# A decoder layer on one core: six score banks in turn, row-wise work moved from VectorE to ScalarE, feed-forward products one chunk at a time

### What is the reference?

```python
# 1. x1 = layernorm(x + WKV(x) @ Wo.T + bo); WKV has two running sums over the 2048 tokens, 1024 channels
x = _layernorm(x + _L0_attn_ref(...))
# 2. attention to the context: 2048 queries, 1601 keys, one head of width 256
x1, x2 = layernorm(x, g1, b1), layernorm(ctx_768, g2, b2)
q, k, v = x1 @ Wq + bq, x2 @ Wk + bk, x2 @ Wv + bv
attn = softmax(einsum('bqe,bke->bqk', q, k) * 256 ** -0.5)
x = _layernorm(x + (attn @ v) @ Wo + bo)
# 3. feed-forward, 256 -> 1024 -> 256
xq = clip(round(x * 127 / max|x|), -128, 127) * max|x| / 127      # per token
wq = clip(round(w1 / mean|w1|), -1, 1) * mean|w1|                 # ternary
h = silu(depthwise_conv1d(xq @ wq.T) + conv_b)                    # three taps along the tokens
x = _layernorm(x + bit_linear(h, w2))                             # h and w2 quantised the same way
```

### Which lines change?

- The scores of the key chunks 0 to 2, the query products and the w1 products take six banks (5, 0, 1, 2, 3, 4) in one common turn; the scores of the last, 65 wide key chunk go to the free columns of the other weighting bank. A product waits until what stood in its bank six uses ago has been read.
- ScalarE makes the normalised rows of x1 (all chunks) and x2 (chunks 0 to 2), and of x2's quantisation the multiplication with rounding and the scaled high part. VectorE keeps the scales, the subtraction of the rounding constant, and makes the low part (before: GpSimd).
- The high half of a query comes straight from the bank on ScalarE, the low half straight from the bank on VectorE; the float32 copy between is gone.
- The w1 products of chunk 0 stand in tiles 9 to 12, those of chunk 1 in tiles 13 to 16; the ternary weights are made in tiles 4 to 7 and not 8 to 11. The transposed x2 of chunk j is asked for after the tile 4j + 8 and not 4j + 7.

```diff
     for c in range(CT):
         for h in range(2):
-            plan[(TPC * (NCH - 1) + c // 2, 4 * (c % 2) + 2 * h + 1)] = [("hidden", h, c)]
+            plan[(TPC * (h + 2) + 1 + c // 2, 3 + 3 * (c % 2))] = [("hidden", h, c)]
     plan[(NT + 1, 7)] = [("edge", 0, 0)]
-    n, table, used = 0, {}, {bank: 0 for bank in (0, 4, 5)}
-    for spot in sorted(plan):
-        table[spot] = []
-        for use in plan[spot]:
-            bank = (5, 0)[n] if spot[0] < 0 else 4 + n % 2
-            table[spot].append((bank, used[bank], *use))
-            used[bank] += 1
-            n += 1
-    return table
-
-
-USES = bank_uses()
-WHERE = {use[2:]: use[:2] for uses in USES.values() for use in uses}
-USED = {bank: 1 + max(use[1] for uses in USES.values() for use in uses if use[0] == bank) for bank in (0, 4, 5)}
+    return plan
+
+
+SIDE = bank_uses()
+RING = (5, 0, 1, 2, 3, 4)
+
+
+def ring_places():
+
+    order = [use for i in range(2) for use in SIDE[(-1, i)]]
+    for n in range(NT + 2):
+        for q in range(2 * KCH):
+            if n < NT and q < KCH - 1:
+                order.append(("s", n, q))
+            order += SIDE.get((n, q), [])
+    before = {use: order[m - len(RING)] if m >= len(RING) else None for m, use in enumerate(order)}
+    return {use: RING[m % len(RING)] for m, use in enumerate(order)}, before
+
+
+PLACE, BEFORE = ring_places()
...
+        def bank_read(eng, use):
+
+            kind, m, i = use
+            if kind == "s":
+                eng.wait_ge(S["p_out"], KCH * m + i + 1)
+            elif kind == "qk":
+                eng.wait_ge(S["q_lo"], 2 * m + i + 1)
+            elif kind == "hidden":
+                eng.wait_ge(S["hidden_read"], CT * m + i + 1)
+            elif kind == "wmean":
+                eng.wait_ge(S["wmean_read"], 1)
+            else:
+                eng.wait_ge(S["edge_read"], 1)
+
+        def score(n, kc):
+
+            if kc < KCH - 1:
+                return ps[:, PLACE[("s", n, kc)], 0:KEY_CHUNKS[kc][1]]
+            return ps[:, 6 + (n + 1) % 2, C + 1:C + 1 + KEY_CHUNKS[kc][1]]
...
                 turn_p(n)
                 j, t = divmod(n, TPC)
-                if t == TPC - 1:
-                    if j:
-                        turn_xq(j - 1)
-                    if j + 2 < NCH:
-                        turn_z(j + 2)
+                if t == TPC - 1 and j + 2 < NCH:
+                    turn_z(j + 2)
+                if t == 0 and j >= 2:
+                    turn_xq(j - 2)
+            turn_xq(NCH - 2)
...
+                    eng.wait_ge(S["wmean_read"], 1)
                 eng.tensor_scalar(wrnd[:, q], w1raw[:, q], ffs[:, 4:5], RND, ALU.mult, ALU.add).then_inc(S["w_step"], 1)
                 eng.wait_ge(S["w_step"], 2 * i + 1)
                 eng.tensor_scalar(wrnd[:, q], wrnd[:, q], RND, 1.0, ALU.subtract, ALU.min).then_inc(S["w_step"], 1)
@@ -466,11 +487,8 @@
                 if n >= 2:
                     eng.wait_ge(S[f"d_lo{b}"], 16 * (n // 2))
                 eng.tensor_tensor(p16[:, b, 1, 0:TK], p32[:, b], p16[:, b, 0, 0:TK], ALU.subtract).then_inc(S["p_lo"], 1)
-                if j == 2:
+                if j == 1:
                     ternary(t)
-                if j and t == TPC - 1:
-                    eng.wait_ge(S["xq_hi"], j)
-                    eng.tensor_tensor(by_tiles(xqh[:, 1]), xq32, by_tiles(xqh[:, 0]), ALU.subtract).then_inc(S["xq_lo"], 1)
 
...
+                for kind, j, i in SIDE.get(spot, ()):
                     b = j % 2
-                    if kind in ("wmean", "edge"):
-                        continue
-                    if kind == "hidden":
-                        eng.wait_ge(S["taps"], 1)
-                    eng.wait_ge(S[f"bank{bank}_filled"], n + 1)
                     if kind == "qk":
-                        if 2 * j + i >= 2:
-                            eng.wait_ge(S["q_lo"], 2 * j + i - 1)
-                        eng.activation(q64[:, i], ps[:, bank], ACT.Identity, bias=QKB[:, i:i + 1], scale=WS / PS).then_inc(S[f"bank{bank}_read"], 1)
-                        eng.wait_ge(S[f"bank{bank}_read"], n + 1)
+                        src = ps[:, PLACE[(kind, j, i)]]
+                        eng.wait_ge(S["qk_ps"], 2 * j + i + 1)
                         if j >= 2:
                             eng.wait_ge(S["s_ps"], KCH * TPC * (j - 1))
-                        eng.activation(qT[:, b, 2 * i], q64[:, i], ACT.Copy).then_inc(S["q_hi"], 1)
+                        eng.activation(qT[:, b, 2 * i], src, ACT.Identity, bias=QKB[:, i:i + 1]).then_inc(S["q_hi"], 1)
                     elif kind == "hidden":
-
-                        eng.activation(hidden(i, j), ps[:, bank], ACT.Identity, bias=ffc[:, i, 3:4],
+                        eng.wait_ge(S["taps"], 1)
+                        eng.wait_ge(S["hidden_ps"], CT * j + i + 1)
+                        eng.activation(hidden(i, j), ps[:, PLACE[(kind, j, i)]], ACT.Identity, bias=ffc[:, i, 3:4],
                                        scale=ffc[:, i, 1:2]).then_inc(S["a_mid"], 1)
 
+            def x1_rows(j):
+                eng.wait_ge(S["x1_scale"], 2 * (j + 1))
+                for t in range(TPC):
+                    tile = xres[:, TPC * j + t]
+                    eng.activation(tile, tile, ACT.Identity, bias=lnw[:, 0, 2, t:t + 1],
+                                   scale=lnw[:, 0, 3, t:t + 1]).then_inc(S["x1_done"], 1)
+
+            def x2_rows(j):
+                eng.wait_ge(S["x2_scale"], j + 1)
+                for t in range(TPC):
+                    tile = xres[:, TPC * j + t]
+                    eng.activation(tile, tile, ACT.Identity, bias=lnw[:, 1, 2, t:t + 1],
+                                   scale=lnw[:, 1, 3, t:t + 1]).then_inc(S["x2_done"], 1)
+
+            def xq_round(j):
+                eng.wait_ge(S["qs_out"], j + 1)
+                if j:
+                    eng.wait_ge(S["xq_lo"], j)
+                for t in range(TPC):
+                    eng.activation(xq32[:, t], by_rows(xres[:, TPC * j + t]), ACT.Copy, bias=RND, scale=qsc[:, 1, t:t + 1]).then_inc(S["xq_rnd"], 1)
+
+            def xq_scaled(j):
+                eng.wait_ge(S["xq_int"], j + 1)
+                if j:
+                    eng.wait_ge(S["d_xq"], 16 * j)
+                for t in range(TPC):
+                    eng.activation(xqh[:, 0, :, t], xq32[:, t], ACT.Copy, scale=qsc[:, 2, t:t + 1]).then_inc(S["xq_hi"], 1)
+
             def z_high(j):
-                eng.wait_ge(S["x1_done"], j + 1)
+                eng.wait_ge(S["x1_done"], TPC * (j + 1))
                 if j:
                     eng.wait_ge(S["d_z"], 16 * j)
                 for t in range(TPC):
                     eng.activation(zh[:, 0, :, t], by_rows(xres[:, TPC * j + t]), ACT.Copy, scale=zsc[:, j, t:t + 1]).then_inc(S["z_hi"], 1)
 
-            def xq_high(j):
-                eng.wait_ge(S["xq_out"], j + 1)
-                if j:
-                    eng.wait_ge(S["d_xq"], 16 * j)
+            def xq_high():
+                eng.wait_ge(S["xq_out"], 1)
+                eng.wait_ge(S["d_xq"], 16 * (NCH - 1))
                 eng.activation(by_tiles(xqh[:, 0]), xq32, ACT.Copy).then_inc(S["xq_hi"], 1)
...
                     seeds(0, 2 * TPC, "y_var", "y_seed", u // CT - 1)
+                if CT <= u < CT * (NCH - 1) and c == 7:
+                    x1_rows(u // CT - 1)
...
-                        eng.activation(p32[:, b, k0:k0 + w], ps[:, kc, 0:w], ACT.Exp, bias=ebias[:, n:n + 1], scale=1 / PS).then_inc(S["p_out"], 1)
+                        eng.activation(p32[:, b, k0:k0 + w], score(n, kc), ACT.Exp, bias=ebias[:, n:n + 1], scale=1 / PS).then_inc(S["p_out"], 1)
...
+                if n in (1, 3):
+                    x1_rows(NCH - 2 + n // 2)
                 if t == TPC - 1 and j + 2 < NCH:
                     z_high(j + 2)
                 if t == 2 and 0 < j < NCH:
-                    seeds(0, TPC, "x2_var", "x2_seed", j - 1)
+                    seeds(1, TPC, "x2_var", "x2_seed", j - 1)
+                    x2_rows(j - 1)
                 if t == TPC - 1 and 0 < j < NCH:
-                    xq_high(j - 1)
+                    xq_round(j - 1)
+                if t == 0 and j >= 2:
+                    xq_scaled(j - 2)
...
+                stt(lnw[:, 0, 2, 0:TPC], mv[:, 0, 0:TPC, 0], -1.0, lnw[:, 0, 3, 0:TPC], ALU.mult, ALU.mult).then_inc(S["x1_scale"], 1)
                 then(eng.tensor_tensor(zsc[:, j], lnw[:, 0, 0, 0:TPC], lnw[:, 0, 3, 0:TPC], ALU.mult))
-                eng.tensor_tensor(zsc[:, j], zsc[:, j], lnw[:, 0, 3, TPC:2 * TPC], ALU.mult).then_inc(S["x1_done"], 1)
+                eng.tensor_tensor(zsc[:, j], zsc[:, j], lnw[:, 0, 3, TPC:2 * TPC], ALU.mult).then_inc(S["x1_scale"], 1)
 
             def z_low(j):
                 eng.wait_ge(S["z_hi"], TPC * (j + 1))
@@ -897,43 +941,44 @@
                 last.then_inc(S["z_lo"], 1)
...
             def bank_step(spot):
-                for bank, n, kind, j, i, *kc in USES.get(spot, ()):
-                    b = j % 2
```

(135 more changed lines are left out.)

17 lines of the change are left out of this document (5 added, 12 removed).

### Where does the old version spend its time?

The page is one execution under the profiler, slowest core; times in us unless marked ns, Lnnn a source line. Parts: engine busy times, 40 slices in busy tenths (PEclk is TensorE's granted clock), DMA queues, the critical chain, the costliest instruction groups (busy, mean ns, idle before and its releaser), DMA issues.

```text
span 595.8 us, 6923 instructions
## 1 busy us (share of the span) xinstructions
PE 446.6 (75%) x2357; PEld 263.4 (44%) x2357; DVE 487.8 (82%) x952; ACT 308.6 (52%) x447; POOL 285.9 (48%) x232
## 2 busy tenths in 40 slices
PE   1754898999889989998888987976898552722770
PEld 1643544555454545564445533541464430212660
DVE  3887678997998999997998599599688845998693
ACT  5254565556646546554453633433454423994664
POOL 6337198887858868571424233856222310005720
PEclk9865999999999999999999987995998975965695
DMA  8903200000010000112635335524332311000003
GB/s 244 331 0 92 85 2 0 2 0 1 0 37 0 1 0 2 36 62 80 123 86 122 87 87 116 98 57 74 78 59 58 67 26 36 0 0 0 2 27 115
DMA packets 84200, 34.19 MB, mean 57 GB/s; under 512 B 72640, under 2 KB 81985, under 8 KB 84164
## 3 DMA queue, kind: packets, MB, share of 16 engines
q1 hardware_dynamic: 84164, 33.74, 23.0%
HBM read 13.81 MB, written 2.10 MB: 27 GB/s over the span
## 4 chain that ended last, share of the span: by engine, by line
DVE 44%; PE 20%; ACT 13%; POOL 11%; issue 10%; DMA 2%; ACTq 0%; DVEq 0%; POOLq 0%
PE ps L1213 19%; DVE reg L748 14%; DVE reg L1000 4%; POOL reg L440 3%; POOL reg L483 2%; DVE xres L745 2%; DVE reg L745 2%; ACT reg L638 2%; DVE xres L748 2%; DVE stats L754 2%; POOL reg L372 2%; ACT reg L511 2%; DVE reg L744 2%; DMA reg<-reg 1%; DVE reg L913 1%
## 5 line engine op out<-in xcount | busy, mean ns | idle before, releaser
L1213 PE MATMUL ps<-reg 128*128 128x512 f16 (+2 forms) x892 | 203.6, 387 | 21.5 <-ACT reg L612 8.9
L1213 PEld LDWEIGHTS ps<-reg 128*128 128x128 f16 (+2 forms) x892 | 114.0, 131 | 109.2 <-ACT reg L612 13.8
L468 POOL TENSOR_TENSOR reg<-reg 128x1601 f16<-128x1601 f32 x16 | 51.9, 3243 | 118.1 <-ACT reg L644 118.1
L1213 PE MATMUL ps<-keysT,reg 128*128 128x512 f16 (+2 forms) x320 | 78.9, 372 | 15.7 <-ACT reg L638 15.7
L1213 PE MATMUL ps<-vals,reg 128*128 128x257 f16 (+1 forms) x624 | 77.5, 284 | 7.1 <-DVE xres L748 7.1
L1213 PEld LDWEIGHTS ps<-vals,reg 128*128 128x128 f16 (+1 forms) x624 | 62.0, 101 | 20.3 <-issue 7.3
L638 ACT ACTIVATE reg<-ps,reg 128x512 f32<-128x512 f32 x64 | 32.8, 596 | 71.5 <-DVE reg L745 71.5
L748 DVE SCALAR_TENSOR_TENSOR reg<-ps,ffc,reg 128x511 f32<-128x511 f32 (+2 forms) x56 | 45.7, 823 | 17.2 <-ACT reg L573 10.8
L1213 PE MATMUL ps<-reg,w1q 128*128 128x512 f16 (+1 forms) x160 | 34.6, 356 | 31.7 <-DMA reg<-reg 19.4
L1213 PEld LDWEIGHTS ps<-keysT,reg 128*128 128x128 f16 (+1 forms) x320 | 26.3, 102 | 70.9 <-issue 47.3
L748 DVE SCALAR_TENSOR_TENSOR reg<-ps,reg 128x512 f32<-128x512 f32 x64 | 43.0, 674 | 14.3 <-issue 7.6
(11 more groups left out here) (160 smaller groups left out, 720.6 us busy)
## 6 DMA issues: line engine op xcount, KB each, us to landing
xres<-in_x SPq DMA_DIRECT2D x4, 512.0 KB, 5.6
out<-xres SPq DMA_DIRECT2D x4, 512.0 KB, 2.9
reg<-in_xw SPq DMA_DIRECT2D x1, 1280.0 KB, 7.5
xres<-in_ctx SPq DMA_DIRECT2D x1, 1152.0 KB
reg<-in_xT SPq DMA_DIRECT2D x2, 514.0 KB, 9.1
reg<-in_xT SPq DMA_DIRECT2D x2, 513.0 KB, 4.0
reg<-in_WkT SPq DMA_DIRECT2D x1, 1024.0 KB, 7.6
reg<-in_WvT SPq DMA_DIRECT2D x1, 1024.0 KB, 9.8
```

Source lines behind the costliest of these rows:

```text
L468: eng.tensor_tensor(p16[:, b, 1, 0:TK], p32[:, b], p16[:, b, 0, 0:TK], ALU.subtract).then_inc(S["p_lo"], 1)
L1213: return eng.matmul(out_, lhsT, rhs, start=start, stop=stop, skip_group_check=loose)
```

### How long did it take before?

| | us |
|---|---|
| median of 3 runs (lowest to highest) | 599.15 (598.14 to 599.36) |
| the profiled execution | 597.6 |
| its span in the trace | 595.8 |
| 272 to 389 us, attention: TensorE / VectorE / ScalarE / GpSimd busy | 102.46 / 95.89 / 51.47 / 45.09 of 117 |
| 389 to 484 us, attention with w1 products: the same | 74.66 / 74.75 / 35.30 / 31.96 of 95 |
| 484 to 596 us, the rest of the feed-forward: the same | 44.97 / 84.31 / 70.95 / 24.17 of 112 |

### Faster or slower?

The kernel now needs 1.4% more time.

| | before | after |
|---|---|---|
| median, us (lowest to highest) | 599.25 (598.14 to 601.71) | 609.85 (606.61 to 612.52) |
| ratio after / before, 95% interval | | 1.0145 (1.0102 to 1.0187) |
| span of the profiled execution, us | 595.8 | 610.1 |

A forecast was written before the change was run, and what follows sets the result against it. The prediction saw TensorE in the attention held by VectorE's uneven work and the previous tile's exp. Gain 24 less 9 for late x2 and 1 for the last key chunk is 14, so 585 us, 8 in 10 between 574 and 595.

The forecast's parts named there:

- 24 us of gain in the attention: Attention, 272 to 484 us: most of 15.7 us and nearly all of 7.1 us of waits back, plus a few from clock.
- late copies of x2: Transposed x2 needed by TensorE in tiles 9 and 13: 4 to 6 us lost at each, 9 in all.
- the last key chunk: Attention: its scores are tied to VectorE's start of the same tile, costing 1 or 2 us.
- strongest way to the other side: Handshakes stop both engines 10 us or more per chunk, common turn gives little: 602 us; chance of slower 0.07.
- everything behind 484 us: The tail after the attention, claimed to be unchanged by the change.
- VectorE's relief: Attention: about 18 us of normalised rows, scalings and rounding off VectorE, less some 6 us for low parts taken over.
- 22.8 us of waits: TensorE's attention waits, 15.7 and 7.1 us: most of the first and nearly all of the second expected back.
- the few us that the prediction expected from the clock: Attention on TensorE: a few us gained from matmuls that no longer run at a lowered clock.
- The 15.7 us behind the exp: Attention: TensorE's waits as each tile's scores hang on the previous tile's exp; most expected back.
- the 7.1 at the end of the stage: Attention's end: VectorE busy with convolution steps of tiles 12 to 15 when last weighting needs its bank; nearly all expected back.
- the price of the scalings: Attention on VectorE: three scalings of up to 4.17 us each, counted as removed.

### Why was the prediction wrong?

Forecast were 585 us, with 24 us of gain in the attention, 9 lost to late copies of x2 and 1 to the last key chunk; measured were 609.85 after 599.25. The largest error is the gain: net of the last key chunk it was 10.8 us and not 23. Two losses that the forecast put at nothing come on top, 5 to 6 us at one step of VectorE behind the attention and 1.6 to 5 in the WKV stage. The largest loss, the late copies at the w1 products, was in the forecast.

**The main cause.** The changed kernel makes the rounded, transposed x2 in four handovers between VectorE and ScalarE over two tiles and asks for the transpose one tile later, and three places, where an engine takes its work in order, stand and wait for it. They cost 10.3 us at the first two and 5 to 6 at the third, which is most of what the change loses. At the first w1 product of chunk 0 and of chunk 1 TensorE waits 3.6 and 3.4 us, and ScalarE stands behind that product for 9.8 and 9.6 us with the next exp, which starts 4 us after its bias is ready. In tile 9 TensorE's clock is lowered afterwards too (the next 18 matmuls took 3.78 us, 2.17 without the wait). With only the first two products of each chunk moved from steps 3 and 6 to steps 6 and 7 of the tile, the kernel took 599.93 us, about 10 us less and no more than the kernel before. The third place is VectorE's step for the edge between two halves of the convolution: it waited 4.8 us for products that waited 5.9 us for the same kind of copy, and the last attention rows were read 7.4 us after their matmuls had ended. With only this step moved behind the last normalisation the kernel took 602.54 us (ratio to the kernel before 1.0049 after 1.0145), and the stretch behind the last weighting went from 117.7 to 112.6 us.

**The late copy in the attention was foreseen, and its size too.** The prediction put 9 us on the two places; moving the products away gave back 10.3 us of attention. It was right on this term, though not in its parts: it booked 4 to 6 us of waiting at each place, TensorE waited 3.6 and 3.4, and the other 3 to 4 us are matmuls at a lowered clock. Its strongest way to the other side, engines stopped for 10 us at each chunk while the rest gives little, comes near to what the attention did (218.7 us after 218.5), but it ended at 602 us, since it left out the stages on both sides as well.

**The edge step was missed.** The prediction called everything behind 484 us, the end of the last weighting, unchanged. It looked at the products with w1 in tiles 9 and 13 and didn't follow the third copy, that of chunk 2, to its first reader. The copy is asked for after tile 16 instead of tile 15, and its reader stood ahead of the last rows in VectorE's order. That was worth 5 to 6 us: the stretch got 5.1 us shorter with the step moved, and 6.1 with x2 made the old way.

**The x1 rows in the WKV stage were missed.** The prediction let the change act in the attention only, where ScalarE has over 120 us to spare, and put nothing on the x1 rows of chunks 0 and 1, which ScalarE makes before it. In the WKV stage ScalarE takes its work in turn between TensorE and VectorE: it stood 3.2 us for the scales, worked 2.1 us on the rows, and the next exp came late. The stage took 200.6 us with the rows and an undisturbed clock, 199.1 without them, and 205.5 in the profile of the changed kernel: there the clock was lowered behind both stops, 1.7 us each, and 1.5 us more went to a lowered clock at the start of the stage, which isn't the rows' doing. The times don't confirm it by themselves: with these rows back on VectorE the kernel took 607.23 us, ratio 1.0113 (1.0064 to 1.0163) after 1.0145 (1.0102 to 1.0187). What an engine has idle in total doesn't tell what it has idle at that place in its order.

**The gain in the attention was put at more than double.** With the two late products, the edge step and the x1 rows out of the way the attention took 207.6 us after 218.5, so the rest of the change (banks in turn, rows on ScalarE, products spread out) is worth 10.8 us and not 24. That kernel took 589.27 us, ratio 0.9811 (0.9767 to 0.9855). The step that failed is the one from VectorE's relief to time. The relief itself came, and larger than counted: the prediction took about 18 us off VectorE and gave it 6, and from the first row maximum to the end of the last weighting VectorE was busy for 144.5 us in the kernel of 589 us, 24.1 less than the 168.6 before. But its idle time there rose from 39.4 to 52.7 us, 24.0 of it behind ScalarE's first pass over the w1 products (10.8 before). TensorE's idle time fell by 6.5 us only, from 34.0 to 27.4, where the prediction took most of 22.8 us of waits as saved; its busy time fell by 4.3, which are the few us that the prediction expected from the clock. The 15.7 us behind the exp and the 7.1 at the end of the stage are gone, but the last key chunk's scores, which stand in the other weighting bank, wait for VectorE to start the tile: 23.3 us in the changed kernel and 24.4 in the one of 589 us. The prediction had put 1 or 2 us on that tie. Whether the tie itself sets the pace, or TensorE would wait as long somewhere else, isn't shown. Moving these scores alone behind half of the weighting didn't help (613.97 us): TensorE waited 7.4 and 7.5 us at the late w1 products, and VectorE's waits for scores rose from 5.0 to 22.1 us.

A smaller point is the price of the scalings. The prediction counted three sets of four at up to 4.17 us; the trace before has 4.17, 5.04 and, where GpSimd is idle, 1.14. So about 3 us of a long one are a wait behind GpSimd, and such a wait can move to another instruction. Two rows of the changed kernel show one, GpSimd's low part of the weights and a 128x4 product of VectorE:

```profile
407.97 3.23 POOL L489 TENSOR_TENSOR reg<-reg 128x1601 f16<-128x1601 f32 x1 [11.20 <-ACT reg L685]
```

```profile
408.45 2.75 DVE L812 TENSOR_TENSOR lnw<-lnw 128x4 f32<-128x4 f32 x1 [0.51 <-ACT lnw L513]
```

Both end at 411.20; beside an idle GpSimd the same product takes 0.16 us. "A DVE instruction with two SBUF inputs contends with a GpSimd instruction that reads SBUF", says the Trainium skill (SBUF — State Buffer, "Who interferes with whom"); these rows agree.

**The sum as measured.** 10.8 us gained, 10.3 lost to the late copy at the w1 products, 5 to 6 to the edge step, 1.6 to 5 to the x1 rows with their clock: 6 to 10 us slower, against 10.6 by the medians. The kernel with all three edits bears out that the three losses are separate: it came out at 0.981 (0.977 to 0.986) of the kernel before, where the single ratios multiplied give 0.985.

**Whose fault the late copy is.** With the rounding and scaling of x2 back on VectorE, and the products left in their new places, the w1 products of chunks 0 and 1 and the edge waited for no copy any more, but VectorE's tiles 7, 11 and 15 got longer, TensorE's waits for VectorE rose from 23.3 to 34.2 us, and the kernel took 608.55 us. So the copy is late because of how it is made and asked for, and not because of where its readers stand. Which share the four handovers have and which the request one tile later isn't known, since this run undid both. With the readers moved instead, the attention took 208.4 us and not 222.3, so the new way is the cheaper one if its readers stand where they can wait.

**Still open.** The kernel of 589 us still has 24.4 us of TensorE's time behind VectorE's start of a tile. No run tried another place for the last key chunk together with the three edits, so what that tie costs once the late copies are out of the way isn't known.

### What carries over to other kernels?

When work moves to an idle engine, follow its result to every first reader and ask what stands behind that reader in its engine's order; a wait of 3.4 us at one product held three engines here. Place the first reader of a late copy behind work that doesn't need it: two such moves gave 10 and 5 to 6 us, more than moving the work back, after which the kernel still took 608.55. Relief of the busiest engine isn't time by itself: 24 us less work on VectorE became 11 us, while its waits for ScalarE grew. And before an instruction's time is booked as saved, compare it with the same instruction elsewhere in the trace, since a part of it may be a wait that can move to another instruction.

### What did the runs show of the hardware?

- A stop of TensorE of 2.6 us in the dense WKV stage lowered its clock in some executions only: in the profiles of the changed kernel, of the one with the last key chunk moved and of the one with the rounding back, both groups of matmuls behind it were slow (23.5 and 45.9 us); with the w1 products moved one of two was (21.8 and 45.9), with the edge step moved none (21.8 and 44.2). Stops of 1.2 to 1.6 us at the same places, in the kernel before and with the x1 rows on VectorE, lowered it in none.
- The same holds for the stop of 2.5 us ahead of the first WKV products: the 90 matmuls behind it took 21.1 to 21.2 us in the first three of these profiles and 19.6 in the others.
- The length of the stop alone doesn't decide it. In tile 13 of the kernel with the w1 products moved, TensorE stopped for 1.56 us after more than 20 us of unbroken work, and the granted clock went from 1.00 to 0.50 (1.2 GHz) about 1 us after it had gone on (0.87 from 431.75 to 433 us, 0.50 from 433 to 436).
- A 128x4 product on VectorE took 2.75 us beside GpSimd's 3.23 us subtraction and ended with it; 0.16 us where GpSimd was idle.
